# Key and feature products of an attention block issued in alternation, on four 32-row strips instead of two

## What was changed

The functions `key_scores` and `feature_scores` become one. For item g it issues the four staircase products, then in turn one pass of key products for the two strips of item g (into the key pair) and one pass of feature products for the two other strips of the same groups (item g ^ 1, into the feature pair). There are eight key passes and twelve feature passes in an item of a full block; the last four feature passes stand alone. All waits of both functions stand ahead of the staircase products. VectorE writes the masked features to the place of item g ^ 1.

```diff
-def key_scores(n, g):
+def key_feature_scores(n, g):
     if g == 0:
         pe.wait_ge(max_placed, 32 * (n + 1))
         pe.wait_ge(q_low_ready, n + 1)
         pe.wait_ge(kf_tok_ready, n + 1)
         wait(pe, f_ready, GROUPS * n)
+        pe.wait_ge(qf_low_ready, n + 1)
+        pe.wait_ge(kf_low_ready, n + 1)
+        wait(pe, state_ready, added_until(n - 2))
     if g == 1:
         pe.wait_ge(p_ready, GROUPS * n + 1)
+        pe.wait_ge(f_ready, GROUPS * n + 1)
     if g == 2:
         wait(pe, ctx_parts, 2 * n)
         pe.wait_ge(qs_max, GROUPS * min(n + 1, LAST) + 2)
+        pe.wait_ge(v_ready, min(n + 2, NBLK))
+        pe.wait_ge(p_ready, GROUPS * n + 2)
     if g == 3:
         wait(pe, y_ready, n)
         pe.wait_ge(p_ready, GROUPS * n + 3)
+        pe.wait_ge(kf_tok_ready, min(n + 2, NBLK))
+        pe.wait_ge(f_ready, GROUPS * n + 3)
...
+    key_turns = [(side, gi, i) for side in sides(n) for gi in range(GS) for i in range(2)]
+    feature_turns = [(side, gi, i) for side in sides(n) for gi in range(GS) for i in range(3)]
+    for k, turn in enumerate(feature_turns):
+        if k < len(key_turns):
+            m = key_part(*key_turns[k])
+            if k == len(key_turns) - 1:
+                m.then_inc(ks_product, 1)
+        m = feature_part(*turn)
+    m.then_inc(f_product, 1)
...
-        key_scores(before, 0)
-        feature_scores(before, 0)
+        key_feature_scores(before, 0)
...
 def masked_features(n, g):
+    item = g ^ 1
...
-            feats[:, g, :, :, :].rearrange("p h s q -> p h (s q)"),
+            feats[:, item, :, :, :].rearrange("p h s q -> p h (s q)"),
```

More of the change, by code:

```diff
@@ L1499, in maxima_state @@
                                         m.then_inc(inc_product, 1)
[L1501 to L1529, removed]
                                 def state_part(n):
@@ L1583, in key_scores @@
                                         pe.wait_ge(p_ready, GROUPS * n + 3)
-                                    dst = pairs[K_PAIR[g]]
+                                        pe.wait_ge(kf_tok_ready, min(n + 2, NBLK))
+                                        pe.wait_ge(f_ready, GROUPS * n + 3)
+                                    k_dst, f_dst = pairs[K_PAIR[g]], pairs[F_PAIR[g]]
                                     half, rows = divmod(g, 2)
@@ L1592, in key_scores, with key_part @@
                                             nc.tensor.matmul(
-                                                dst[:, bank, :].rearrange("p (g s q) -> p g s q", s=2, q=P)[:, :, side, :],
+                                                k_dst[:, bank, :].rearrange("p (g s q) -> p g s q", s=2, q=P)[:, :, side, :],
                                                 left[:, :], steps[:, GS * half:GS * (half + 1), ROWS * rows + bank, :],
                                                 start=(side == 0), stop=False)
-                                    for side in sides(n):
+                                    def key_part(side, gi, i):
@@ L1597, in key_scores @@
                                         at = (n - side) % RING
[L1598 to L1606, removed]
@@ L1607, in key_scores @@
-                                    m.then_inc(ks_product, 1)
+                                        for bank, of, group, r in heads_of(g):
+                                            if of == gi:
+                                                m = nc.tensor.matmul(
+                                                    k_dst[:, bank, (2 * gi + side) * P:(2 * gi + side + 1) * P],
+                                                    k_mix[strip(r), group, at, :], q_parts[i][strip(r), n % 3, group, :],
+                                                    start=False, stop=(side == last_side and gi == GS - 1 and i == 1))
@@ new lines, in key_part, with feature_part @@
+                                        return m
+                                    parts = ((kf_high, qf_high), (kf_high, qf_low), (kf_low, qf_high))
+                                    def feature_part(side, gi, i):
+                                        at, (kf, qf) = (n - side) % RING, parts[i]
+                                        for bank, of, group, r in heads_of(g ^ 1):
+                                            if of == gi:
+                                                m = nc.tensor.matmul(
+                                                    f_dst[:, bank, (2 * gi + side) * P:(2 * gi + side + 1) * P],
+                                                    kf[strip(r), at, group, :], qf[strip(r), n % 2, group, :],
+                                                    start=(side == 0 and gi == 0 and i == 0),
+                                                    stop=(side == last_side and gi == GS - 1 and i == 2))
+                                        return m
@@ L1648, in _ @@
                                     if before >= 0:
-                                        key_scores(before, 1)
-                                        feature_scores(before, 1)
+                                        key_feature_scores(before, 1)
                                     if older >= 0:
@@ L1663, in _ @@
                                     if before >= 0:
-                                        key_scores(before, 2)
-                                        feature_scores(before, 2)
+                                        key_feature_scores(before, 2)
                                     if older >= 0:
@@ L1676, in _ @@
                                     if before >= 0:
-                                        key_scores(before, 3)
-                                        feature_scores(before, 3)
+                                        key_feature_scores(before, 3)
                                     if now:
@@ L1931, in masked_features @@
                                         m = nc.vector.tensor_tensor(
-                                            feats[:, g, :, 0, :], src[:, :, 0, :],
+                                            feats[:, item, :, 0, :], src[:, :, 0, :],
                                             gmask[:, 0:1, :].broadcast_to([P, ROWS * GS, P]), ALU.mult)
```

## The computation

```python
q_prime, q_ls = _sb_features(q, proj, is_query=True)      # exp(q @ proj - ...), 24 features
k_prime, k_ls = _sb_features(k, proj, is_query=False)
global_scale = q_ls + k_ls
kv = jnp.cumsum(k_prime[..., :, :, None] * v[..., :, None, :], axis=-3)
global_out = jnp.einsum('bhlm,bhlmd->bhld', q_prime, kv)
g_scores = jnp.einsum('bhmd,bhnd->bhmn', q_prime, k_prime) * SCALE + mask   # feature products
global_qk = jnp.where(g_scores <= 0, 0.0, g_scores)
l_scores = jnp.einsum('bhmd,bhnd->bhmn', q, k) * SCALE + mask               # key products
...
local_score = jax.nn.softmax(l_scores - log_norm, axis=-1) - global_qk * g_prime_scale
out = jnp.einsum('bhmn,bhnd->bhmd', local_score, v) + global_out * g_prime_scale
return ctx @ out_w.T + out_b
```

## Baseline

| | before |
|---|---|
| time, median of 3 (lowest to highest) | 1399.99 us (1398.77 to 1400.64) |
| profiled execution: time, span of its records | 1401.35 us, 1399.6 us |
| TensorE products busy, whole span | 1211.5 us (87%) |
| VectorE, ScalarE, GpSimd busy | 963.0, 673.8, 434.3 us |
| TensorE busy, VectorE busy, granted clock in 380 to 1180 us | 759.18 us, 525.29 us, 0.99 |
| key products (L1602), high part | 992 products, 70.5 us busy |
| feature products (L1524), each of the three parts | 992 products, 89.9 us busy |

### Profiler output for the unedited kernel

How to read it: one execution, slowest core, us unless ns; L and a number is a source line. 1 busy time by engine, 2 the same in 40 slices (tenths; PEclk the granted TensorE clock), 3 DMA queues, 4 the chain that set the end, 5 groups by cost and what they waited for, 6 DMA issues and landing times. The chain is left out here.

```text
span 1399.6 us, 37446 instructions
## 1 busy us (share of the span) xinstructions
PE 1211.5 (87%) x15774; PEld 746.1 (53%) x15774; DVE 963.0 (69%) x1644; ACT 673.8 (48%) x1276; POOL 434.3 (31%) x347
## 2 busy tenths in 40 slices
PE   3987966479589999999999899999999987978946
PEld 1522412334357777777777677776777764423312
DVE  5199799847356676766666676766667654398798
ACT  2744543325354645455464545455454535735523
POOL 3085193000232322222232322222232210292490
PEclk9998987779789999999999999999999998988977
DMA  6000000005300000000000000000000000000101
GB/s 179 1 0 1 1 0 0 1 12 156 88 17 11 13 15 11 18 11 18 11 18 11 18 10 11 18 11 18 10 19 11 11 3 1 0 0 9 52 0 60
DMA packets 40708, 29.86 MB, mean 21 GB/s; under 512 B 9696, under 2 KB 36448, under 8 KB 40544
## 3 DMA queue, kind: packets, MB, share of 16 engines
q1 hardware_dynamic: 35936, 19.10, 4.8%
q10 hardware_dynamic: 4608, 8.39, 2.1%
HBM read 14.64 MB, written 12.58 MB: 19 GB/s over the span
## 5 line engine op out<-in xcount | busy, mean ns | idle before, releaser
L1906 DVE TENSOR_REDUCE neg_max<-pair 128x4 bf16<-128x1024 f32 (+1 forms) x128 | 152.2, 1189 | 106.9 <-PE pair L1477 106.7
L1926 DVE TENSOR_TENSOR feats<-pair,gmask 128x1024 f32<-128x1024 f32 x120 | 146.8, 1223 | 83.2 <-PE pair L1524 83.2
L1777 ACT ACTIVATE probs<-pair 128x1024 f32<-128x1024 f32 x120 | 122.4, 1020 | 82.2 <-PE pair L1602 82.1
L423 PE MATMUL ffn_ps<-ffn_act,w 128*64 128x512 f32 x96 | 60.4, 715 | 69.4 <-ACT ffn_act L555 69.3
L582 POOL TENSOR_TENSOR ffn_c_y<-ffn_yz,ffn_c_first 128x1024 f32<-128x1024 f32 x16 | 50.8, 3172 | 213.8 <-DVE ffn_c_first L682 213.8
L433 PE MATMUL ffn_ps<-ffn_act,w 128*128 128x512 f32 x192 | 111.0, 707 | 0.0
L1349 POOL TENSOR_TENSOR k_mix<-k,k_lowhigh 128x512 f16<-128x512 f32 x32 | 37.0, 1156 | 226.2 <-ACT k_lowhigh L1737 226.2
L399 PE MATMUL ffn_ps<-xn_ch,w 128*128 128x512 f32 x192 | 93.9, 613 | 6.5 <-issue 6.5
L1524 PE MATMUL pair<-qf_high,kf_high 32*128 32x128 f16 x992 | 89.9, 215 | 0.1
L1524 PE MATMUL pair<-qf_high,kf_low 32*128 32x128 f16 x992 | 89.9, 215 | 0.0
L1524 PE MATMUL pair<-qf_low,kf_high 32*128 32x128 f16 x992 | 89.9, 215 | 0.0
(11 more groups left out here) (254 smaller groups left out, 3464.1 us busy)
## 6 DMA issues: line engine op xcount, KB each, us to landing
log_k<-logs_sb SPq DMA_DIRECT2D x8, 1024.0 KB, 5.4
log_blk<-log_k ACTq DMA_DIRECT2D x32, 256.0 KB, 2.7
x_tok<-L_attn_x_dram SPq DMA_DIRECT2D x8, 512.0 KB, 8.2
out_dram<-x_tok SPq DMA_DIRECT2D x8, 512.0 KB, 2.9
qkv_rows<-L_attn_Wqkv_w_dram SPq DMA_DIRECT2D x1, 768.0 KB, 5.4
stair_own_r<-max_rows SPq DMA_DIRECT2D x32, 4.0 KB, 1.7
stair_prev_r<-max_rows SPq DMA_DIRECT2D x32, 4.0 KB, 1.8
w<-L_ffn_cn_w_dram SPq DMA_DIRECT2D x1, 256.0 KB, 7.0
```

What stands on the lines that cost most here:

```text
L423: nc.tensor.matmul(ps3[0:D3, :], w3[:, :], act2[:, :], start=True, stop=True).then_inc(l3_done, 1)
L1777: nc.scalar.activation(probs[:, g, :, :, :].rearrange("p h s q -> p (h s q)"), src.rearrange("p h s q -> p (h s q)"), ACT.Exp)\
L1906: nc.vector.tensor_reduce(neg_max[:, GS * half:GS * (half + 1), ROWS * rows:ROWS * (rows + 1)] .rearrange("p g b -> p b g"), pairs[Q_PAIR[ ...
L1926: m = nc.vector.tensor_tensor(feats[:, g, :, :, :].rearrange("p h s q -> p h (s q)"), src.rearrange("p h s q -> p h (s q)"), flat(gmask[:, ...
```

## A guess before measuring

The prediction took TensorE to bound the attention, busy 759 of 800 us. Per block it summed -0.37 + 0.06 + 0.5, about +0.2 us, times 31 some 6 us slower: 1406 us, range 1388 to 1436.

## Timing with the edit

The edit cost 1.0% of the run time.

The kernel after the change took 1413.89 us (median; 1412.54 to 1415.57) beside 1399.83 us for the kernel before: a ratio of 1.0101, interval 1.0084 to 1.0119. It is slower by 14 us, 1.0%. The forecast was 1406 us in a range of 1388 to 1436 us: the time lies in the range and on the forecast side, but the loss is 14 us where 6 us were forecast.

What follows compares the result with a forecast made beforehand.

Steps and rivals of the forecast that it cites:

- Four strips side by side: Key and feature passes on TensorE: four strips run side by side as two do, shedding 0.46 us per item.
- The other case: Key and feature passes on TensorE: four strips don't run side by side, keys end 0.4 us later per item, near 1440 us.
- Item 0: First item of a step: the next stairs wait for its exponential on ScalarE, so its gain is lost.
- Item 1: Second item of a step: no wait for the exponential follows at once, so 0.37 us is gained.
- Item 2: Third item: transposes behind it wait for the exponential its keys release; the gain becomes waiting, plus 0.06 us lost.
- Item 3: Last item: its stairs now wait for the copy kf_tok, delaying keys, exponential and products behind; 0.5 us lost.

## Review

### Why the change lost, and why the forecast had the side and not the size

The forecast took the two more strips to run beside the first two and then priced, per block, what each of the four items passes on: nothing in item 0, 0.37 us gained in item 1, 0.06 us lost in item 2, 0.5 us lost in item 3. That is about 0.2 us lost in a block, 6 us in all.

**Main cause.** The change put all waits of a merged key-and-feature function ahead of its first products. In the last of the four items, that makes the four staircase products (the stairs) wait for ScalarE's copy `kf_tok`, which only the feature products need, as they write into the pair that the copy reads. Before, they started without waiting; after, TensorE stood 0.69 us there in a step, and the stretch ahead of them grew from 5.60 to 6.35 us. The waits of TensorE, summed over the whole execution after the change (us in total, times, longest), show what the four places of a step cost, the transposes of `ctx`, item 3's stairs, item 1's stairs and the probability products:

```profile
PE pair L1625 <- ACT probs L1774: 26.7, 30, 0.9
...
PE pair L1572 <- ACT kf_tok L1756: 21.2, 30, 1.0
...
PE pair L1572 <- DVE feats L1924: 15.8, 27, 1.4
PE ps_local L1521 <- ACT probs L1774: 15.2, 30, 0.9
```

Before, the second and third were absent, and the first and fourth were these:

```profile
PE pair L1624 <- ACT probs L1777: 13.5, 30, 0.5
...
PE ps_local L1551 <- ACT probs L1777: 0.8, 2, 0.4
```

Together they grew by 13.2 + 21.2 + 15.8 + 14.4 = 64.6 us, more than the 49.9 us by which TensorE's busy time fell. These four rows alone leave a loss of 14.7 us; other waits shrank by some 2 us, and the two profiled executions differ by 12.4 us, the medians by 14.1 us. Summed over 30 steps of the two traces, the stretch ahead of item 3's stairs grew by 23.2 us and the one behind item 1's stairs shrank by 10.5 us. With that last item alone put back to keys first, features behind them and its feature waits in between, the kernel took 1393.96 us, 0.55% faster than before the change instead of 1.0% slower.

**Four strips side by side: right.** The forecast took it that two more strips of 32 rows would run beside the first two. After the change a key pass and a feature pass start 0.01 us apart, and the eighth pair of passes started 0.40 us after the first (721.49 to 721.89), 0.057 us a turn, the pace of the key passes alone before (eight in 0.46 us); the forecast had allowed 0.064 us a turn, from 0.016 us for each of four products. The Trainium skill, "TensorEngine Tiling (Array Packing)", Key Properties, says that tiles can load weights and multiply independently; this trace agrees. The other case, strips that don't run side by side, was priced near 1440 us, outside the forecast's own range; it did not occur.

**Item 0, counted as 0: nearly right.** I had the next stairs wait for ScalarE's exponential. After the change they wait for VectorE's masked features too, and lose 0.09 us a step:

```profile
712.19 1.22 DVE L1924 TENSOR_TENSOR feats<-pair,gmask 128x1024 f32<-128x1024 f32 x1 [1.10 <-PE pair L1593]
...
712.41 1.00 ACT L1774 ACTIVATE probs<-pair 128x1024 f32<-128x1024 f32 x1
...
713.56 0.27 PE L1572 MATMUL pair<-stair_own_r,stair_own_l 128*128 128x256 bf16 x1 [0.56 <-DVE feats L1924]
```

The features end no later than the exponential: both records end at 713.41 us. But the stairs began 0.15 us behind them, where before the change, with the wait for the exponential alone, they began 0.06 us behind it (710.02 to 710.08). With the feature waits moved behind the stairs, both records again ended together, the stairs followed 0.05 us later, and the loss was gone.

**Item 1, counted as 0.37 us gained: right.** No wait stands in the stretch behind it, and that stretch went from 7.80 to 7.39 us, 0.41 us gained.

**Item 2, counted as 0.06 us lost: it was 0.00.** The keys came no later, because four strips kept the pace of two, and the transposes behind them wait for the exponential that the keys release: 2.28 us before and after. With this item's order put back as well as the last one's, the kernel took 1392.93 us, against 1393.96 us with the last one's alone.

**Item 3, counted as 0.5 us lost: the step that failed.** The wait was the right one, and the whole delay passed on to the products behind it, as forecast; but it was 0.75 us. I let the stairs start as soon as the record of `kf_tok` ends, and put the restart of TensorE behind it at nothing. After the change that record ended at 728.74 + 0.59 = 729.33 us, and the first staircase product started at 729.58, 0.25 us later. The other waits ahead of these stairs had ended by 728.00 us, where VectorE finished `x_tok` (727.59 + 0.41). The copy itself came no later: its record ended 6.10 us behind the start of the transposes of `ctx` both before (695.73 to 701.83) and after (723.23 to 729.33), and 6.10 + 0.25 is the 6.35 us of the stretch. That is the missing size: 0.25 us times 30 steps is 7.5 us of the 8 us between forecast and loss, and item 0's 0.09 us is offset by items 1 and 2, which came out 0.10 us better together. Thirty times the 0.42 us of a regular step is 12.6 us; the whole attention grew by 13.2 us in the profiled executions. What is left of the 14.1 us between the medians was not broken down.

**Alternation itself is no cost.** With the feature waits behind the stairs and all four items alternating the kernel took 1388.94 us, 0.98% faster than before. With the waits ahead of the stairs and no alternation, keys first and features behind them, it took 1427.67 us, 1.8% slower. Against the kernel before, the ratio is 1.0101 for the change, 1.0178 with its waits and no alternation, 0.9902 with alternation and the waits moved: under the waits of the change the order is worth 0.8% to the good, and the place of the waits costs 2.0%.

### What to carry to other kernels

Where two stages are merged into one stream of instructions, each wait belongs ahead of the first instruction that needs it, not at the head of the merged stage: here the place of the waits decided between 1.0% slower and 1.0% faster. TensorE time that is shed counts only where the next thing on TensorE doesn't wait for another engine; of the four places of this step one gave 0.41 us back, and in another 0.44 us became waiting, to the last hundredth. And the price of a new wait is read from the end of the releaser's record plus a restart (0.05 to 0.25 us here), not from the record alone.

### What the runs showed of the hardware that I had not expected

By their recorded starts, products on one pair of strips overtook products issued ahead of them on another pair. In the kernel with all waits ahead of the stairs, eight key passes issued first and twelve feature passes behind them on the two other strips, the first feature pass started at 715.62 us, ahead of the last three key passes (715.66, 715.72, 715.78). The effect reaches VectorE, first in the kernel before the change, then in that kernel:

```profile
709.24 1.22 DVE L1926 TENSOR_TENSOR feats<-pair,gmask 128x1024 f32<-128x1024 f32 x1 [1.54 <-PE pair L1524]
...
716.50 1.23 DVE L1923 TENSOR_TENSOR feats<-pair,gmask 128x1024 f32<-128x1024 f32 x1 [1.34 <-PE pair L1593]
```

There its masked features began 716.50 - 714.83 = 1.67 us after item 0's stairs, against 709.24 - 707.36 = 1.88 us before the change, where both stages used the same strips, and 712.19 - 710.75 = 1.44 us with the passes alternating. VectorE's start shows that the two stages overlapped; the order itself rests on the recorded starts. The Trainium skill, "TensorE: Matmul & The Clock Gate", The mechanism, has matmuls start and end in program order, with no reordering; the starts recorded here differ, and the measurement decides.

The restart after a wait isn't one figure. From the end of the releaser's record to the first product it took 0.25 us for stairs behind `kf_tok` (729.33 to 729.58), 0.15 us for stairs behind the masked features (713.41 to 713.56; with the order put back under the change's waits, where the features ended last by 0.24 us, 717.73 to 717.88), and 0.06 us for transposes behind an exponential (722.15 + 1.02 = 723.17 to 723.23). Stairs that waited for an exponential alone also took 0.06 us (710.02 to 710.08), so a restart of the stairs behind ScalarE isn't long in itself. When the wait for `kf_tok` stood between products and not ahead of them, the first feature product came 0.05 us after the copy's record (718.96 to 719.01), so the copy's signal was there by then. Why the stairs need 0.25 us behind this copy was not tried and stays open.
